# Causal attention with exponentials over three PSUM banks on two buffers, in place of two banks on three buffers

**Profiler page.** How to read it: one execution, slowest core, us unless ns; L and a number is a source line. 1 busy time by engine, 2 the same in 40 slices (tenths; PEclk the granted TensorE clock), 3 DMA queues, 4 the chain that set the end, 5 groups by cost and what they waited for, 6 DMA issues and landing times. The chain is left out here.

```text
span 3090.2 us, 63830 instructions
## 1 busy us (share of the span) xinstructions
PE 2461.4 (80%) x24662; PEld 1413.2 (46%) x24666; DVE 1590.0 (51%) x2576; ACT 1790.6 (58%) x2672; POOL 724.2 (23%) x991
## 2 busy tenths in 40 slices
PE   4888888984788599559999999999998763558643
PEld 2555555553666466333333333333333652446532
DVE  4767677687665367455445544554453661210121
ACT  2443535353554245259999999999996230426221
POOL 1203030210000067422122111211121217340433
PEclk9999999997888799879999999999998875778866
DMA  5810000001000134637655665566651433556546
GB/s 188 276 52 1 1 1 1 1 1 31 1 1 1 18 119 143 143 92 133 127 96 118 126 121 106 107 129 126 109 96 36 147 130 112 174 169 207 185 148 231
DMA packets 264327, 309.19 MB, mean 100 GB/s; under 512 B 112880, under 2 KB 192496, under 8 KB 263920
## 3 DMA queue, kind: packets, MB, share of 16 engines
q1 hardware_dynamic: 251056, 271.20, 35.6%
q0 software_dynamic: 12288, 33.57, 3.3%
q10 hardware_dynamic: 704, 0.53, 0.1%
HBM read 157.62 MB, written 147.59 MB: 99 GB/s over the span
## 5 line engine op out<-in xcount | busy, mean ns | idle before, releaser
L1780 ACT ACTIVATE at_PT<-at_pS 128x1024 f32<-128x1024 f32 (+2 forms) x1152 | 1001.8, 1271 | 7.4 <-PE at_pS L1807 7.3
L1638 POOL TENSOR_SCALAR_AFFINE_SELECT at_PT<-at_PT 128x256 f32<-128x256 f32 (+1 forms) x384 | 196.7, 521 | 819.2 <-ACT at_PT L1780 818.8
L1807 PE MATMUL at_pS<-hd_QT,hd_KT 99*32 99x512 bf16 (+3 forms) x5120 | 317.4, 351 | 6.6 <-DVE at_QT L1752 5.1
L1807 PE MATMUL at_pS<-at_QT,at_KT 99*32 99x512 bf16 (+3 forms) x5120 | 314.6, 348 | 1.5
L2351 PE MATMUL tl_bank<-tl_W,tl_xT 128*128 x896 | 240.8, 409 | 72.7 <-issue 61.3
L1728 DVE COPY at_OT<-at_pO 128x512 f32<-128x512 f32 x64 | 44.3, 692 | 475.4 <-PE at_pO L1825 470.6
L1825 PE MATMUL at_pO<-at_PT,at_V 128*32 128x512 f32 (+3 forms) x2560 | 285.7, 528 | 1.2 <-issue 0.9
L1825 PE MATMUL at_pO<-at_PT,hd_V 128*32 128x512 f32 (+3 forms) x2560 | 286.6, 528 | 0.0
L1807 PEld LDWEIGHTS at_pS<-hd_QT,hd_KT 99*32 99x32 bf16 x5120 | 110.3, 95 | 267.4 <-ACT at_PT L1780 175.9
L1807 PEld LDWEIGHTS at_pS<-at_QT,at_KT 99*32 99x32 bf16 x5120 | 110.6, 95 | 261.2 <-ACT at_PT L1780 176.6
L521 ACT ACTIVATE la_ft<-la_ft 128x1024 f32<-128x1024 f32 x128 | 135.2, 1056 | 161.2 <-DVE la_ft L374 161.0
(11 more groups left out here) (341 smaller groups left out, 4255.2 us busy)
## 6 DMA issues: line engine op xcount, KB each, us to landing
tl_xin<-rows_in SPq DMA_DIRECT2D x56, 512.0 KB
rows_out<-tl_yout SPq DMA_DIRECT2D x56, 512.0 KB
score_terms<-at_parts SPq DMA_DIRECT2D x60, 384.0 KB, 4.7
rows_in<-la_zeros SPq DMA_DIRECT2D x8, 2048.0 KB
rotated_qk<-qk_qkT SPq DMA_DIRECT2D x16, 1024.0 KB, 4.3
at_qk<-rotated_qk SPq DMA_DIRECT2D x60, 256.0 KB, 4.3
rows_in<-la_zeros SPq DMA_DIRECT2D x4, 3072.0 KB
values<-qk_rv SPq DMA_DIRECT2D x64, 192.0 KB, 4.6
```

Source lines behind the costliest of these rows:

```text
L1638: nc.gpsimd.affine_select(out=d, in_=d, compare_op=ALU.is_ge, fill=0.0, base=0, pattern=of, channel_multiplier=-1).then_inc(masked, 1)
L1780: nc.scalar.activation(PT[u % 6][:, 0:banks, 0:width], pS[u % 3][:, 0:banks, 0:width], ACT.Exp, scale=HD ** -0.5).then_inc(exp_done, 1)
L1807: last = mm(pS[u % 3][r:r + 32, b, col:col + 512 - off], KT[par][0:KS, h, kb * P + r:kb * P + r + 32], QT[par][0:KS, h, c * 512 + off:(c + ...
```

**Timings so far.**

| what | before |
|---|---|
| median of three executions | 3090.47 us |
| profiled execution | 3092.65 us |
| its span | 3090.2 us |
| PE busy, whole span | 2461.4 us (80%) |
| ACT busy, whole span | 1790.6 us (58%) |
| POOL busy, whole span | 724.2 us (23%) |
| stage 1367 to 2371 us: PE, ACT busy | 999.80, 1001.81 us |
| stage 1367 to 2371 us: granted TensorE clock | 1.00 of full speed |

**Task.**

```python
scores = jnp.einsum('bhqd,bhkd->bhqk', q, k) * scale
causal = jnp.triu(jnp.ones((T, T), dtype=bool), k=1)
scores = jnp.where(causal[None, None], -jnp.inf, scores)
attn = jax.nn.softmax(scores, axis=-1).astype(v.dtype)
out = jnp.einsum('bhqk,bhkd->bhqd', attn, v)
```

**Patch.** A unit is now a list of (step, head) blocks that may cross the border of a step. The full-width blocks of a chunk are cut into units of three banks (of two where the count asks for it), the 384-column step keeps two units of two banks, and the 256- and 128-column steps share one unit of three banks. `pS` becomes two buffers of three banks, `PT` four of three; both keep their total size. There are 52 units in an iteration instead of 72. A unit's scores are all issued in the turn of its first block, and a unit with two diagonal steps is masked in two instructions. `LAG` stays 2.

```diff
+    def unit(blocks, banks, width, places):
+        for block, place in zip(blocks, places):
+            PLACE[block] = (len(UNITS), *place)
+        UNITS.append((blocks, banks, width))
+
+    for c in range(QC):
+        wide = [(STEPS.index((c, kb)), h) for kb in range(4 * c + 1) for h in range(4)]
+        count = (2, 8, 12, 18)[c]
+        while wide:
+            size = -(-len(wide) // count)
+            unit(wide[:size], size, 512, [(k, 0) for k in range(size)])
+            wide, count = wide[size:], count - 1
+        n = STEPS.index((c, 4 * c + 1))
+        for h in (0, 2):
+            unit([(n, h), (n, h + 1)], 2, 3 * P, [(0, 0), (1, 0)])
+        unit([(n + 1, h) for h in range(4)] + [(n + 2, h) for h in range(4)], 3, 512,
+             [(h // 2, h % 2 * 2 * P) for h in range(4)] + [(2, h * P) for h in range(4)])
...
-    PT = [mem.sb(f"PT{s}", [P, 2, 512]) for s in range(6)]
+    PT = [mem.sb(f"PT{s}", [P, 3, 512]) for s in range(4)]
...
-    pS = [mem.ps(f"pS{s}", [P, 2, 512]) for s in range(3)]
+    pS = [mem.ps(f"pS{s}", [P, 3, 512]) for s in range(2)]
...
-                for u in MASKS:
-                    n, heads, banks, width = UNITS[u]
-                    pool.wait_ge(exp_done, it * NU + u + 4)
+                for u, n, count, bank, width in MASKS:
+                    pool.wait_ge(exp_done, it * NU + u + 3)
...
-                for u, (n, heads, banks, width) in enumerate(UNITS):
+                for u, (blocks, banks, width) in enumerate(UNITS):
                     act.wait_ge(scored, it * NU + u + 2)
 
-                    user = UNITS[u - 6][0] if u >= 6 else UNITS[u - 6][0] - NST
+                    user = UNITS[u - 4][0][-1][0] - (NST if u < 4 else 0)
                     act.wait_ge(pv_done, it * NST + user + 1 + AHEAD)
-                    nc.scalar.activation(PT[u % 6][:, 0:banks, 0:width], pS[u % 3][:, 0:banks, 0:width], ACT.Exp,
+                    nc.scalar.activation(PT[u % 4][:, 0:banks, 0:width], pS[u % 2][:, 0:banks, 0:width], ACT.Exp,
                                          scale=HD ** -0.5).then_inc(exp_done, 1)
...
-                for u, (of, heads, banks, width) in enumerate(UNITS):
-                    if of != n:
+                for u, (blocks, banks, width) in enumerate(UNITS):
+                    if blocks[0][0] != n:
                         continue
                     pe.wait_ge(exp_done, it * NU + u + 1)
```

More of the change, by code:

```diff
@@ L1578, in attention @@
     UNITS, PLACE = [], {}
[L1579 to L1585, removed]
+    def unit(blocks, banks, width, places):
[14 more added lines that the diff above has]
+             [(h // 2, h % 2 * 2 * P) for h in range(4)] + [(2, h * P) for h in range(4)])
     NU = len(UNITS)
     AHEAD = 6
-    assert NU % 6 == 0
+    assert NU % 4 == 0
     TURNS = [[n] for n, (c, kb) in enumerate(STEPS) if kb < 4 * c + 3]
@@ L1594, in attention @@
     NTURN = len(TURNS)
-    MASKS = [u for u, (n, *_) in enumerate(UNITS) if STEPS[n][1] >= 4 * STEPS[n][0]]
+    MASKS = []
+    for u, (blocks, banks, width) in enumerate(UNITS):
+        diagonal = [(n, h) for n, h in blocks if STEPS[n][1] >= 4 * STEPS[n][0]]
+        for n in sorted({n for n, h in diagonal}):
+            heads = [h for of, h in diagonal if of == n]
+            MASKS.append((u, n, len(heads), PLACE[n, heads[0]][1], P * (4 - STEPS[n][1] + 4 * STEPS[n][0])))
     NM = len(MASKS)
+    MASKED_AT = {n: k + 1 for k, (u, n, *_) in enumerate(MASKS)}
     qk = [mem.sb(f"qk{k}", [P, 512]) for k in range(2)]
@@ L1610, in attention @@
     terms_in = [[mem.sem(f"terms_in{k}{x}") for x in range(2)] for k in range(2)]
-    pS = [mem.ps(f"pS{s}", [P, 2, 512]) for s in range(3)]
+    pS = [mem.ps(f"pS{s}", [P, 3, 512]) for s in range(2)]
     pO = [mem.ps(f"pO{s}", [P, 512]) for s in range(2)]
-    shT = pS[0][:, :, :].rearrange("p b n -> p (b n)")
+    shT = pS[0][:, 0:2, :].rearrange("p b n -> p (b n)")
     shr = QT[1][:, 3, :].bitcast(fp32)
@@ L1628, in body @@
             def body(it, par, j, more):
-                for u in MASKS:
-                    n, heads, banks, width = UNITS[u]
-                    pool.wait_ge(exp_done, it * NU + u + 4)
[L1632 to L1635, removed]
+                for u, n, count, bank, width in MASKS:
+                    pool.wait_ge(exp_done, it * NU + u + 3)
+                    if width >= 3 * P:
+                        d, of = PT[u % 4][:, bank:bank + count, 0:P], [[0, count], [1, P]]
+                    elif width == 2 * P:
+                        d, of = PT[u % 4][:, 0:2, :].rearrange("p b (x w) -> p (b x) w", w=256)[:, :, 0:P], [[0, 4], [1, P]]
                     else:
-                        d, of = PT[u % 6][:, 0, :].rearrange("p (x w) -> p x w", w=P), [[0, 4], [1, P]]
+                        d, of = PT[u % 4][:, 2, :].rearrange("p (x w) -> p x w", w=P), [[0, 4], [1, P]]
                     nc.gpsimd.affine_select(out=d, in_=d, compare_op=ALU.is_ge, fill=0.0, base=0, pattern=of,
@@ L1771, in _ @@
         def _(act):
-            act.sem_inc(exp_done, 3)
+            act.sem_inc(exp_done, 2)
             def body(it, par, j, more):
-                for u, (n, heads, banks, width) in enumerate(UNITS):
+                for u, (blocks, banks, width) in enumerate(UNITS):
                     act.wait_ge(scored, it * NU + u + 2)
-                    user = UNITS[u - 6][0] if u >= 6 else UNITS[u - 6][0] - NST
+                    user = UNITS[u - 4][0][-1][0] - (NST if u < 4 else 0)
                     act.wait_ge(pv_done, it * NST + user + 1 + AHEAD)
-                    nc.scalar.activation(PT[u % 6][:, 0:banks, 0:width], pS[u % 3][:, 0:banks, 0:width], ACT.Exp,
+                    nc.scalar.activation(PT[u % 4][:, 0:banks, 0:width], pS[u % 2][:, 0:banks, 0:width], ACT.Exp,
                                          scale=HD ** -0.5).then_inc(exp_done, 1)
@@ L1791, in scores @@
                 c, kb = STEPS[n]
-                off = max(0, kb - 4 * c) * P
                 if (c, kb) in ((0, 0), (2, 0)):
@@ L1799, in scores @@
                     pe.wait_ge(ones_made, 1)
-                for u, (of, heads, banks, width) in enumerate(UNITS):
-                    if of != n:
+                for u, (blocks, banks, width) in enumerate(UNITS):
+                    if blocks[0][0] != n:
                         continue
                     pe.wait_ge(exp_done, it * NU + u + 1)
-                    for h in heads:
-                        _, b, col = PLACE[n, h]
+                    for of, h in blocks:
+                        c, kb = STEPS[of]
+                        off = max(0, kb - 4 * c) * P
+                        _, b, col = PLACE[of, h]
                         for r in range(0, P, 32):
-                            last = mm(pS[u % 3][r:r + 32, b, col:col + 512 - off], KT[par][0:KS, h, kb * P + r:kb * P + r + 32],
+                            last = mm(pS[u % 2][r:r + 32, b, col:col + 512 - off], KT[par][0:KS, h, kb * P + r:kb * P + r + 32],
                                       QT[par][0:KS, h, c * 512 + off:(c + 1) * 512], start=True, stop=True)
@@ L1819, in values @@
                 if kb >= 4 * c:
-                    pe.wait_ge(masked, it * NM + MASKS.index(u) + 1)
+                    pe.wait_ge(masked, it * NM + MASKED_AT[n])
                 else:
-                    pe.wait_ge(exp_done, it * NU + u + 4)
+                    pe.wait_ge(exp_done, it * NU + u + 3)
                 for h in range(4):
@@ L1825, in values @@
                     last = mm(pO[c % 2][32 * h:32 * h + 32, off:512], V[par][:, kb, VCOL[h]:VCOL[h] + 32],
-                              PT[u % 6][:, b, col:col + 512 - off], start=(kb == 0), stop=(kb == 4 * c + 3))
+                              PT[u % 4][:, b, col:col + 512 - off], start=(kb == 0), stop=(kb == 4 * c + 3))
                 last.then_inc(pv_done, 1)
```

**After the run.** The kernel now needs 9.4% more time.

The changed kernel takes 3386.41 us, the median of eight executions (3373.81 to 3393.99), against 3095.71 us for the kernel before, the median of eight as well (3082.05 to 3098.75; the three given above had 3090.47). The ratio is 1.0944, with a 95% interval of 1.0923 to 1.0965: slower by some 290 us.

The account below looks back on a forecast made before the run. ScalarE was taken to set the attention stage's pace. New waits of 90 us in full steps and some 20 at diagonals, less a fifth, with the saving already inside the cycle, gave 3180 us, slower, range 3110 to 3240.

Parts of the forecast that it names:

- the wait of ScalarE for the values: Attention stage, four-unit-deep tile: for two units in four, the values waited for are issued directly behind this unit's own scores.
- The cycle in three-bank units: Attention full steps: about 6.1 us for three steps against 5.5, 0.2 us a step, 90 us over 28 x 16.
- the fixed part of an exponential that stands alone: Within the three-step cycle: 0.22 us beside 1.28 for one full exponential, from the shortest 512-column row of 645 ns.
- the start of ScalarE: Within the three-step cycle: 0.2 us to start ScalarE after the scores-and-values pairs.
- The diagonals and chunk ends: Diagonal units: the same wait, and masks starting after a 1536-column exponential; 64 chunks at 0.2 to 0.4 us, some 20 us.
- a fifth off the sum: Deduction from the estimated loss, a fifth, for units near chunk borders that miss the wait for values.
- Two PSUM buffers: Score buffers: only the faster case (3069 us; 8% for over 0.5% faster) spoke of two handing over as smoothly as three.
- The saving: ScalarE's exponentials: count falls from 1152 to 832, at 0.07 us fixed each at most 22 us, already inside the cycle.
- The masks: Diagonal units: masks now start after a 1536-column exponential, sharing in 64 chunks at 0.2 to 0.4 us, some 20 us.

**Why the prediction had the right mechanism and a third of its size.**

**The main cause, as forecast.** The changed kernel took 3386.4 us against 3095.7, and the main cause of these 290 us is the wait of ScalarE for the values. With four tiles, a three-bank exponential writes a tile whose last reader is two or three steps back. TensorE works on scores two turns ahead, so where that reader is two steps back its values are issued behind the scores of this very unit. After the change ScalarE idles 265.4 us in 318 such waits; before, in none. With six tiles instead of four, and the units and PSUM buffers as they were, the changed kernel took 3149.6 us instead of 3386.4 (237 us less), with five 3156.2. The kernel before, given four tiles of two banks instead of six, went from 3092.2 to 3563.8 us.

**The cycle in three-bank units: right.** The prediction added up the waits of both engines for three full steps (four heads of 512 columns each) to 6.1 us against 5.5; they take 6.18. Its parts were off by little: the fixed part of an exponential that stands alone was put at 0.22 us and measured 0.17, and the start of ScalarE at 0.2 where 0.31 was measured. Over 28 x 16 full steps the extra is 102 us, where 90 was said.

**The diagonals and chunk ends: the step that failed.** The prediction gave the diagonals "64 chunks at 0.2 to 0.4 us, some 20 us", and took a fifth off the sum for units near chunk borders that miss the wait. What the full-step rate leaves over is 11.1 us an iteration, by the time that each chunk takes, about 178 us in 16, or 2.8 us a chunk. I had priced every full step as if it lay in three-bank units, and the chunk's end by a small surcharge. But the plan of the units, which stood in the diff, cuts the tails of chunks 0, 1 and 3 into two-bank units. Four tiles of two banks reach back only two steps, and there every step waits for values that are issued behind its own scores: values 0.86 us, start 0.31, exponential 1.02, scores 0.44 in strict series, 2.6 to 2.7 us a step instead of 1.835. The diagonal units sit in the same loop (2.58 and 2.71 us between values at the end of chunk 3). With chunk 1 cut into three-bank units but for one, that chunk fell from 17.8 to 14.6 us and the kernel to 3338.0 us. The diagonal by itself was mis-sized too: chunk 2, whose full blocks are all in three-bank units, grew 1.34 us beyond the full-step rate, and with six tiles it was still 0.74 us over the kernel before. The loss grew near the borders, so nothing should have been taken off there.

**Two PSUM buffers: left out.** The cycle above holds the wait for a free bank, but the prediction gave the hand-over between two buffers no term where tiles are enough. The kernel before with two buffers instead of three took 3198.2 us, 106 us more. With six tiles the changed kernel is 57 us over the kernel before, and ScalarE waits 51.3 us for scores. That these 57 us come from the two buffers is likely but not shown, as no run has three-bank units on three.

**The clock: a small part, and not foreseen.** The granted clock was 1.00 through the attention stage before. In the changed kernel it was 0.50 for 34 us of that stage, which cost some 12 us by the longer chunks. It follows no simple count of waits: the kernel before with four tiles, whose TensorE waited 426 us for exponentials, kept 1.00 through the stage.

**The saving: right in size, and not there.** The estimate was that wider exponentials save a fixed part of 0.07 us for each of 320 that fall away, 22 us. The pace shows in the trace after: four 1536-column exponentials in a row span 5.48 us, and less the last one's own 1.45 that is 1.34 us each, or 1.28 and 0.06. But even with six tiles, three full steps came to 5.47 us against 5.50, where four exponentials at 1.34 would take 5.37. So nearly none of it was left. TensorE's own work was 5.16 us (three times 0.86 for values and 0.86 for scores), so the hand-over of scores is the likely reason; no run separates it.

**The masks: not a cause.** The prediction let masks behind a 1536-column exponential share in the 20 us. In the changed kernel TensorE's values waited 1.7 us for masks in all, and 0.8 with six tiles.

**What to carry to other kernels.**

When a ring is cut into fewer, larger pieces of the same total size, work out for each piece, the odd ones included, which instruction frees its slot, and whether that instruction is issued before or after the input of the new piece on the engine that issues both: here one tile more was worth 230 us. Price a loop of mutual waits where the pieces are smallest, not in the regular stretch. A gain in fixed cost per instruction is bounded by its back-to-back pace (0.06 to 0.07 us here), not by the length of one row.

**What the runs showed of the hardware.**

An exponential that starts alone lasts 0.83 ns per column and 0.17 us: medians of 1449 ns for 1536 columns and 1021 or 1018 for 1024, and shortest rows of 805 for 768 and 592 for 512. Back to back, only 0.06 to 0.07 us of the fixed part is left: GpSimd's masks start 0.92 us apart behind a 1024-column exponential in the kernel before, and 1536 columns follow one another every 1.34 us. The Trainium skill, in ScalarE: Activation LUTs, section What ACT_TABLE_LOAD costs, gives 186 ns and 0.833 per element for one with immediate scale and bias, with an overlap of about 93 ns back to back. The slope agrees; the fixed part measured here is 0.17 us alone and 0.06 in a row, the latter an overlap of 0.1.

The median row of 1282 ns for mostly 1024-column exponentials in the kernel before was not their cost. Where ScalarE is fed late, the same exponentials read 1021 ns (four tiles, 3563.8 us) and 1018 ns (two PSUM buffers, 3198.2 us), so a shorter row here marked a slower kernel.

While the granted clock was 0.50, from 1988.8 to 1992.2 us of the run with chunk 1 recut, a row of 16 values matmuls (256 columns and fewer) took 1.50 us, against 0.83 at 1.00.

The Trainium skill says in Perfetto Trace Analysis, section Optimizing Scalar/DVE Operations, that larger operations can help if the engine is saturated, and that breaking up instructions may let work finish sooner if it is not and causes bubbles elsewhere. ScalarE was saturated before (7.4 us idle before exponentials), and larger operations did not help here: the buffers that went with them left it idle for 277.1 us, and even with six tiles the kernel was 1.9% slower. No run here tests the second sentence, on breaking up.
